# Opening of an attention kernel: keys of batch 0 ahead of q's second group, GpSimd's weight split started after batch 0's maxima

## What was changed

The two PSUM banks of q's groups 0 and 1 are exchanged, and the copies of group 1 move behind the keys of batch 0 on ScalarE and behind batch 0's maxima on VectorE. GpSimd waits for those maxima before its first piece. The load of batch 1's context is issued ahead of pieces 4 and 5, and batch 1's `kv` stands four units and one unit earlier among batch 0's score units. In the functions printed above, `s_mx` counts the row maxima of finished batches, `s_wlo` the split pieces.

```diff
--- before.py
+++ after.py
@@ -66,7 +66,7 @@
 XG = ((0, 2), (2, 4), (4, 8))
 QG = [(0, 1, 0, 4), (1, 1, 0, 4), (2, 2, 0, 2), (2, 2, 2, 2)] + [(t0, 2, m, 1) for t0 in (4, 6) for m in range(4)]
 PVB, SIDE = 2, 3
-QBANK = (2, 4)
+QBANK = (4, 2)
 CONST_AT = (11, 10)
 VBANK = ((0, 1, 4, 5), (4, 5))
 DS, AS = 4096.0, 16.0
@@ -381,9 +381,11 @@
             load_x(1)
             load_x(2)
             sp.dma_start(ctx[0], ctx_in[0]).then_inc(s_ctx[0], 16)
-            for q in range(2, FIRST + 2):
+            for q in range(2, FIRST):
                 weight_piece(q)
             sp.dma_start(ctx[1], ctx_in[1]).then_inc(s_ctx[1], 16)
+            for q in range(FIRST, FIRST + 2):
+                weight_piece(q)
 
             def split_some(n):
                 for q in range(*n):
@@ -453,6 +455,7 @@
                 nc.gpsimd.memset(ks[u][96:104, 0:NKEY], MS).then_inc(s_const, 1)
             pool.wait_ge(s_const, 7)
 
+            pool.wait_ge(s_mx, 1)
             for q in range(2, PIECES):
                 c, r = divmod(q, 2)
                 st = wst[:, r, :]
@@ -563,8 +566,8 @@
                 i, part = divmod(n, 2)
                 if n == 0:
                     pe.wait_ge(s_kc, 2 * (b + 1))
-                    if b == 0:
-                        pe.wait_ge(s_qlo, 2)
+                    if b in (0, 2):
+                        pe.wait_ge(s_qlo, b // 2 + 1)
                     elif q_group(b) >= 2:
                         pe.wait_ge(s_side, use_no["q", q_group(b)] + 1)
                 for e in range(2):
@@ -596,6 +599,8 @@
                     pe.wait_ge(s_side, use_no["vt", b] + 1)
                     pe.wait_ge(s_vv, b + 1)
                     wait(pe, s_pvfree, b)
+                    if b == 0:
+                        pe.wait_ge(s_qlo, 2)
                 for h, a in enumerate((vv[b % 3][0:nk, kt, :], ones[0:nk, 0:DH])):
                     for j in range(4):
                         last = mm(ps[32 * j:32 * j + 32, PVB, 256 * h:256 * h + 256].rearrange("p (c t) -> p c t", c=DC), a,
@@ -644,9 +649,9 @@
             for n in range(UNITS):
                 if n in (2, 4, 6, 8):
                     x_turn(3 + n // 2)
-                if n == 10:
+                if n == 6:
                     kv(1, 0)
-                if n == 13:
+                if n == 12:
                     kv(1, 1)
                 s1(0, n)
             turn_max(0)
@@ -1068,9 +1073,6 @@
             x_root(2)
             nc.scalar.preload_act_table_set("natural_log_exp_and_others")
             q_hi(0, 0, 4)
-            q_hi(1, 0, 4)
-            x_hi(2)
-            x_hi(3)
 
             def kv(b, p, r):
 
@@ -1110,6 +1112,9 @@
             for p in range(2):
                 for r in range(2):
                     kv(0, p, r)
+            x_hi(2)
+            x_hi(3)
+            q_hi(1, 0, 4)
             act.wait_ge(s_small, 7 * 16)
             act.wait_ge(s_proto, 2 * 16)
             f(amat[:, :], alog[:, :], ACT.Exp).then_inc(s_cact, 1)
@@ -1488,21 +1493,21 @@
             x_moments(2)
             x_scales(2)
             q_lo(0)
-            q_lo(1)
-            x_lo(2)
-            x_lo(3)
             for p in range(2):
                 k_lo(0, p)
             v_copy(0)
             for i in range(UNITS):
                 unit_max(0, i)
+                if i < 2:
+                    x_lo(i + 2)
                 if i in (3, 5, 7, 9):
                     x_lo(i // 2 + 3)
-                if i == 11:
+                if i == 10:
                     k_lo(1, 0)
             k_lo(1, 1)
             row_max(0)
             shift(0)
+            q_lo(1)
             v_copy(1)
             for i in range(EARLY):
                 unit_max(1, i)
```

## The program it belongs to

```python
x = x + _L0_xattn_ref(_layernorm(x), ctx_1024, ctx_1024, w_q, w_kv, w_concat)
x = x + _L0_attn_ref(_layernorm(x), ...)      # gated recurrence over time
x = x + _L0_ffn_ref(_layernorm(x), ...)       # two of 32 prototypes, low rank

# cross attention
qh = (q @ w_q).reshape(B, L, N_HEAD, D_HEAD).transpose(0, 2, 1, 3)
k, v = split(c @ w_kv)
attn_prob = softmax(einsum('bhid,bjd->bhij', qh, k) / sqrt(D_HEAD))
out = einsum('bhij,bjd->bhid', attn_prob, v) ... @ w_concat
```

## The kernel as it stood

| what | value |
|---|---|
| time, median of 3 runs | 1445.59 us (1444.7 to 1450.34) |
| profiled execution, its own time | 1454.55 us |
| its span | 1451.2 us |
| PE, DVE, ACT, POOL busy | 90%, 68%, 41%, 16% |
| granted TensorE clock, mean | 0.933 |
| chain that ended last | PE 66%, DVE 23%, DMA 4%, ACT 3% |

### Its profile

How to read it: one execution, slowest core, us unless ns; L and a number is a source line. 1 busy time by engine, 2 the same in 40 slices (tenths; PEclk the granted TensorE clock), 3 DMA queues, 4 the chain that set the end, 5 groups by cost and what they waited for, 6 DMA issues and landing times.

```text
span 1451.2 us, 27139 instructions
## 1 busy us (share of the span) xinstructions
PE 1309.1 (90%) x11474; PEld 616.4 (42%) x11474; DVE 992.6 (68%) x1642; ACT 594.5 (41%) x1088; POOL 238.8 (16%) x186
## 2 busy tenths in 40 slices
PE   4698999999999999996697899998989999999788
PEld 3243344344443443343244455544434455545343
DVE  6857677677767777456877888778636768646642
ACT  5254555555555555533513333333234232323320
POOL 5666444444420000000300000000000000000000
PEclk9799999999999999998798899998999999999989
DMA  6878565566542300002042233433214343332201
GB/s 256 310 271 292 209 227 207 197 220 218 208 180 92 121 1 2 1 1 87 30 124 84 81 121 96 124 97 107 103 58 124 110 117 111 109 100 91 91 16 43
DMA packets 52632, 182.62 MB, mean 126 GB/s; under 512 B 6496, under 2 KB 6880, under 8 KB 50464
## 3 DMA queue, kind: packets, MB, share of 16 engines
q1 hardware_dynamic: 50928, 178.58, 35.8%
q0 software_dynamic: 576, 2.10, 0.4%
q10 hardware_dynamic: 1008, 0.23, 0.1%
HBM read 148.37 MB, written 32.51 MB: 125 GB/s over the span
## 4 chain that ended last, share of the span: by engine, by line
PE 66%; DVE 23%; DMA 4%; ACT 3%; issue 2%; SPq 1%; DVEq 0%; ACTq 0%
PE ps L797 15%; PE ps L601 13%; PE ps L541 7%; PE ps L588 6%; PE ps L572 6%; PE ps L696 3%; DVE arena L1601 3%; DVE arena L1598 3%; PE ps L930 3%; PE ps L836 3%; DMA arena<-norm_rows 2%; DVE arena L1401 2%; PE ps L994 1%; DVE arena L1431 1%; PE ps L617 1%
## 5 line engine op out<-in xcount | busy, mean ns | idle before, releaser
L1431 DVE TENSOR_REDUCE arena<-ps 128x1 f32<-128x802 f32 x256 | 248.5, 989 | 142.7 <-PE ps L572 141.1
L1093 ACT ACTIVATE arena<-ps 128x512 f32<-128x512 f32 (+1 forms) x416 | 228.8, 597 | 167.0 <-PE ps L588 165.1
L797 PE MATMUL ps<-arena,wh 128*128 128x512 f16 x1024 | 250.2, 401 | 7.7 <-ACT arena L1169 5.3
L797 PEld LDWEIGHTS ps<-arena,wh 128*128 128x128 f16 x1024 | 102.5, 102 | 139.4 <-issue 29.2
L588 PE MATMUL ps<-arena 104*128 104x512 f16 (+1 forms) x416 | 158.0, 392 | 0.3 <-ACT arena L1093 0.3
L601 PE MATMUL ps<-arena 128*32 128x256 f32 (+1 forms) x1664 | 135.1, 397 | 3.9 <-DVE arena L1450 3.9
L572 PE MATMUL ps<-arena 96*128 96x401 f16 x512 | 133.6, 344 | 5.5 <-issue 2.9
L601 PE MATMUL ps<-arena,ones 128*32 128x256 f32 (+1 forms) x1664 | 130.3, 385 | 0.0
L797 PE MATMUL ps<-arena,wl 128*128 128x512 f16 x512 | 121.0, 379 | 0.0
L468 POOL TENSOR_TENSOR wl<-wst,wh 128x1024 f16<-128x1024 f32 x50 | 107.1, 2142 | 4.2
L541 PE MATMUL ps<-arena 128*64 128x400 f32 (+1 forms) x512 | 104.6, 556 | 1.9 <-DVE arena L1413 1.6
(11 more groups left out here) (242 smaller groups left out, 1667.2 us busy)
## 6 DMA issues: line engine op xcount, KB each, us to landing
arena<-in_ctx SPq DMA_DIRECT2D x16, 3202.0 KB, 12.2
wst<-in_w SPq DMA_DIRECT2D x52, 512.0 KB, 7.7
wh<-w SPq DMA_DIRECT2D x46, 512.0 KB, 3.6
wl<-w SPq DMA_DIRECT2D x46, 512.0 KB, 4.6
arena<-norm_rows SPq DMA_DIRECT2D x64, 256.0 KB, 4.7
w<-wh SPq DMA_DIRECT2D x48, 256.0 KB, 4.6
w<-wl SPq DMA_DIRECT2D x48, 256.0 KB, 5.3
norm_rows<-arena SPq DMA_DIRECT2D x16, 256.0 KB, 2.0
```

The costliest lines, as they stand in the source:

```text
L797: last = mm(bank(j), a[:, c, j % 2, :], b[:, c, :], start=(k == 0), stop=(k == 3 * VC - 1))
L1093: f(pr[k % 2][0:nk, 512 * q:512 * q + 512], ps[0:nk, n % 2, :], ACT.Exp, scale=SC).then_inc(s_exp, 1)
L1431: V.tensor_reduce(mxp[:, n // 2, n % 2:n % 2 + 1], ps[:, o:o + 2, 0:KB], AX.XY, ALU.max).then_inc(s_itemfree, 1)
```

## A guess before measuring

VectorE's copies and maxima bound the opening, TensorE from batch 2's first key products on. Those start near 102 instead of 73.7 us, about 28 us later; less one, 27 us, giving 1472.5 us, range 1464 to 1480 us.

## Measured

New time over old: 1.020, so slower.

The changed kernel takes 1475.2 us (median of 6 runs, 1473.81 to 1482.9), the kernel before 1449.52 us (6 runs, 1444.7 to 1452.76). The ratio is 1.020, with a 95% interval of 1.0174 to 1.0226: it is slower by 25.7 us in the medians. The profiled spans differ by 1481.0 - 1451.2 = 29.8 us, which is 4.1 us more than the medians: the profiled executions (1482.9 and 1454.55 us) are the slowest on record of either kernel.

A forecast was written before the change was run, and what follows sets the result against it.

The forecast's parts named there:

- Six pieces in about 27.5 us, then 1.4 us to the issue: After batch 0's maxima: GpSimd's six split pieces take about 27.5 us, and SyncE issues batch 2's context near 88.4 us.
- 13 to 14 us for the context to land: Batch 2's context load: 13 to 14 us from issue, so its key products start near 102 us instead of 73.70.
- TensorE's fixed order makes the late context a standstill of everything: Batch 2's key products precede batch 0's first value product, so TensorE idles; group 1's VectorE copies there cost nothing.
- The opening's gain of 8 us: Work moved from ahead of batch 0's keys and less waiting save perhaps 8 us; maxima end near 59.5 us.
- At most 1 or 2 us given back later: Behind batch 2's key products the old TensorE-bound order returns at most 1 or 2 us of the delay.
- Less waiting of VectorE's copies beside GpSimd: In the opening, VectorE's copies wait less beside GpSimd; counted within the gain of perhaps 8 us, with no separate size.

## Afterwards

### Why the prediction was right, and which of its terms were off

The prediction was 1472.5 us, 27 us over the 1445.59 us known for the kernel before, in a range of 1464 to 1480 us; measured were 1475.2 us, 25.7 us over the median of all six runs of the kernel before (1449.52 us).

**The main cause** is that TensorE stood idle for 33.4 us ahead of batch 2's key products, which started at 105.96 us instead of 73.70. Their context was issued at 93.21 us instead of 59.10, because SyncE's queue held it behind stores that wait for six split pieces, and the change lets GpSimd begin those pieces only after batch 0's maxima. With GpSimd's wait alone taken out, the changed kernel took 1447.58 us (ratio to before 1.0007, 0.9993 to 1.0022). With the wait alone, and the context of batch 1 moved as it needs, the old kernel took 1480.08 us (1.0201 to 1.0245). With the wait kept but each context issued ahead of the four pieces that stood before it, the changed kernel took 1445.02 us (0.997 to 1.0016). So neither the new order of the other engines, taken as a whole, nor GpSimd's lateness in itself costs anything beyond about 3 us, the upper end of these intervals: the loss needs the late start and the queue order together.

**Six pieces in about 27.5 us, then 1.4 us to the issue.** The prediction took the stretch of the kernel before, 34.29 us, less the 6.85 us in which GpSimd had waited there for a weight piece behind batch 1's context. This held: the six pieces ran from 63.85 to 91.85 us, 28.0 us, and the issue came 1.36 us after them.

**13 to 14 us for the context to land.** From its issue to the start of the products it took 105.96 - 93.21 = 12.75 us, a little less.

**TensorE's fixed order makes the late context a standstill of everything.** This held: in the hole VectorE waited 39.9 us and ScalarE 38.5 us for TensorE. The copies of q's group 1 on VectorE, which now stand behind the maxima, were said to fall into the hole and cost nothing. They ran just ahead of it, at 65.48 to 69.64 us, and kept TensorE waiting 2.39 us; this cost nothing, because TensorE would otherwise have waited so much longer for the context. The Trainium skill, in TensorE: Matmul & The Clock Gate, section "The mechanism", has matmuls start and end strictly in program order; the trace agrees, as nothing behind these products ran for 33.4 us although batch 0's probabilities were ready from about 73.2 us on.

**The opening's gain of 8 us, the term that was mis-sized.** The first maximum did start 8.8 us earlier (32.22 for 41.02 us), but batch 0's maxima ended at 63.68 us instead of 59.5: only 3.8 us earlier than before (67.46). The prediction carried the earlier start through as if the 16 score units kept their pace. VectorE's idle time among them rose from 4.2 us (0.30, 0.90 and 3.02) to 9.5 us (1.76, 3.62 and 4.13), and two x subtractions moved in among them (1.2 us), while two copies among them got shorter by about 1.6 us beside an idle GpSimd: 5.3 + 1.2 - 1.6 is 4.9 of the 5.0 us lost. The added idle time came with issuing batch 1's key products four units and one unit earlier. Putting them back, with the contexts ahead of their pieces, cut VectorE's idle time among the maxima from 9.6 to 4.0 us, ended the maxima 5.7 us sooner and took the kernel from 1445.02 to 1441.02 us. In the early places the two groups of products took 3.96 and 5.04 us, put back they took 2.91 us each, at a granted clock of 0.98 instead of 0.74 between 40 and 60 us, and VectorE stood idle behind them. The place is not all of it: in the kernel before, at the same old places and a granted clock of 0.84, they took 2.91 and 4.60 us. How much is the place and how much the clock was not separated. So the new order of the engines is no loss as a whole because a gain and a loss in it nearly cancel, the loss being the early key products, 4.0 us.

**At most 1 or 2 us given back later.** The delay was 32.26 us at batch 2's key products, 30.07 us at batch 3's (147.79 for 117.72 us) and 29.8 us at the end: 2.5 us came back. A good half of it is one copy of VectorE that TensorE waits for at the end of batch 0, 2.43 us long before and 1.12 us after, with GpSimd at different steps of its work beside it. So the key products were 4 us later than forecast (32.3 for 28.3 us), nearly all from the overrated opening, and 1.5 us more than the forecast 1 us came back. In the profiled spans this leaves 29.8 us for the forecast 27. That the medians (25.7 us) come closer is luck, as they lie 4.1 us less apart than the profiled spans.

**Less waiting of VectorE's copies beside GpSimd.** The direction was right: four copies of about 801 keys took 2.20, 1.06, 1.07 and 1.23 us before, and 0.36 or 0.37 us each with GpSimd idle. The Trainium skill, in SBUF — State Buffer, section "Who interferes with whom", says that a VectorE copy in a two-port mode and a GpSimd instruction exclude one another from a shared pair of ports for a whole instruction; the trace agrees in that the same copies are shorter with GpSimd idle. But it was no reason to stop GpSimd: without the wait the maxima ended at 63.22 us, with it at 63.68 us, as the earlier first maximum (32.22 for 33.71 us) and the shorter copies went into VectorE's idle time among the maxima, 9.5 us with the wait and 7.0 us without. TensorE's two groups of batch 1's key products took longer with the wait (3.91 and 5.01 us for 3.23 and 4.67); why was not separated.

### What to carry to other kernels

Before delaying an engine, follow what its semaphore counts gate in other engines' queues, the queue that issues the DMAs above all: a load that needs nothing from the delayed engine can still stand behind instructions that do. Put the loads that TensorE will need ahead of bulk traffic with slack; the same late GpSimd then cost nothing (1445.02 us for 1475.2). And an earlier start of a stage is only worth what reaches its end: of 8.8 us at the first maximum 3.8 were left at the last, and putting the products of the next batch back to their old places among the units gained 5.7 us there and 4.0 us at the end.

### What the runs showed of the hardware that was not expected

The length of a group of 16 key products changed with the kernel around it, though its work did not. Batch 1's two groups took 3.91 and 5.01 us in the changed kernel. With each context ahead of its four pieces they took 3.96 and 5.04 us at their early places (granted clock 0.74 between 40 and 60 us), and 2.91 us each at their old places (0.98). The kernel before has them at the old places too, and there the first took 2.91 us and the second 4.60 us (0.84). The longer groups went with a lower granted clock; the place alone does not set it.

In the hole of the changed kernel the granted clock was 0.50, the lower of the two levels, and 0.53 from 106 to 112 us; batch 2's key products took 5.61 us. The slow clock added little to the loss, because the kernel before ran them at a low clock too: 0.50 from 70 to 74 us, 0.56 over them, and 5.22 us.
